# A recommender tower on one core: one-hots by single features, TensorE's program written out, and the last two chunks handled by halves

## The chip, the cores and the metric

The kernel runs on one core of a Trainium2 chip. The time is device microseconds (us) of one execution; lower is better. The engines are TensorE (PE; PEld is its weight load), VectorE (DVE), ScalarE (ACT), GpSimd (POOL) and SyncE (SP), which only issues DMAs here. "PEclk" is the granted clock of TensorE as a share of its full 2.4 GHz; 0.50 is 1.2 GHz.

## The reference

For each of 2048 samples, 26 features are looked up in tables of 128 columns, all products of pairs of these vectors (and of each with the sample's dense vector) are formed, and three layers follow. All values are fp32.

```python
e = jnp.stack([tbl_0[ids[:, 0]], ..., tbl_25[ids[:, 25]]], axis=1)      # (2048, 26, 128)
sd = jnp.einsum('bfd,bd->bf', e, dense)
ss = jnp.einsum('bfd,bgd->bfg', e, e)
z = jnp.concatenate([dense, sd, ss[:, iu, ju]], axis=1)                  # iu, ju: f < g
h = jnp.concatenate([z, dense], axis=1)
h = jnp.maximum(h @ W_top1 + b_top1, 0.0)                                # 607 -> 512
h = jnp.maximum(h @ W_top2 + b_top2, 0.0)                                # 512 -> 256
y = h @ W_top3                                                           # 256 -> 1
```

## The kernel before

The 2048 samples go in 8 chunks of 256 (`m`, buffers by `u = m % 2`), each in two halves of 128 (`q`). Every engine has its own program and they meet by semaphores.

Rows come in two ways. 17 features are gathered: GpSimd issues one indirect DMA per feature and half (`gather`, L224), 34 per chunk, into `rows[q]`; a group of four (`TGROUPS`, five groups `t` per half, the last with one gathered feature and the dense vector) may start when TensorE has transposed the same group of the chunk before. TensorE transposes each group into one of two PSUM banks (`transposes`, L584), and ScalarE copies it into `vec[u]` (`copy_transposes`). The other 9 features have tables of 1000 rows that stay in SBUF, split in two parts (`table_hi`, `table_lo`, made once at the start: `upper` on ScalarE, `split` on VectorE, L499). VectorE writes one-hots by comparing the wanted row numbers with `row_of` (`onehots`, L520): the features go in five pairs (four of two, one of one), each pair in four parts `c` of two row blocks `k`, one instruction per `c` and `k` for both features of the pair. The ring of one-hots holds the four parts of one pair. TensorE multiplies them with the tables (`look_up`, L567).

From `vec` TensorE forms all pair products of a sample, four samples side by side (`products_of`, L607; four pieces per half). ScalarE copies them into `gram` (`batch`, two per half). SP stores `gram` to memory, four strips per chunk (`store_products`, L290), and loads them back in the layout of the first layer, six blocks per chunk (`load_pairs`, L312). Then come the layers (`mlp`, h = 0 to 3: first layer in two parts L630/L634, second L641, third L646), with ScalarE's relus and copies between them (L429 to L435) and the output's DMA from ScalarE's queue (L439).

`over_chunks` runs steps 0 and 1, a hardware loop of two turns with two steps each (chunks 2 to 5), step 6 and `last_step` (chunk 7); all engines use it. TensorE's step `m` runs ten units: look-ups of chunk m+1, transposes of the next half, one piece of products of (m, q) in the first four units of each half, and in the second half the layers of chunk m-1. In `last_step` TensorE forms the products of (7, first half), then the transposes of the second half with the layers of chunk 6 between them, the products of (7, second half), and the layers of both halves. SP's `last_step` stores and loads chunk 6 whole, then the halves of chunk 7, in that order. `last_pairs` lies over `rows[0]`, which is free by then.

Of the kernel before, what the change touches and what calls it, by code (L numbers as in the profile page):

```python
# [34 lines left out]
def dlrm_tower(nc: bass.Bass, dense, ids, small_ids, tables, w_pairs, w_top1, b_top1, w_top2, b_top2, w_top3, out):  # L35
# [13 lines left out]
    V = len(ORDER)  # L49
# [61 lines left out]
    products = nc.dram_tensor("products", (NCHUNK - 1 + Q, V * W * CHUNK), fp32, kind="Internal").ap()  # L111

    ctx = ExitStack()
    with ctx:
# [74 lines left out]

        STORES = S  # L190
        LOADS = 2 * KT

        def mlp_fill(m, q):


            return MLP_FILLS * (m if q is None else m + q)
# [46 lines left out]
        def _(sp):  # L243
# [38 lines left out]
            def store_products(m, u, q):  # L282

                run, groups = (m, slice(None)) if q is None else (m + q, slice(q * SUBGROUPS, (q + 1) * SUBGROUPS))
                size = CHUNK if q is None else P
                mine = products[run, 0:V * W * size].rearrange("(a b s n) -> a b s n", a=V, b=W, s=S)

                sp.wait_ge(gram_copied, BATCHES * (Q * m + (Q if q is None else q + 1)))
                for s in range(S):
                    sp.dma_start(mine[:, :, s, :], gram[u][STRIP * s:STRIP * s + V, :, groups]).then_inc(gram_stored, 16)  # L290

            def load_pairs(m, q):

                run, size = (m, CHUNK) if q is None else (m + q, P)
                to, samples = (pairs, slice(None)) if q is None else (last_pairs, slice(q * P, (q + 1) * P))
                mine = products[run, 0:V * W * size]
                sp.wait_ge(gram_stored, 16 * STORES * (run + 1))
                if isinstance(m, int) and m == 0:
                    sp.wait_ge(ones_ready, 1)
                elif q is not None:  # L300
                    sp.wait_ge(last_ones_ready, 1)

                    sp.wait_ge(pairs_ready, 16 * LOADS * run)
                else:

                    sp.wait_ge(mlp_full, mlp_fill(m - 1, None) + 2)
                for t, blocks in enumerate(pair_blocks()):
                    r = 0
                    for start, sequences, row_step, n in blocks:
                        part = bass.AP(tensor=mine.tensor, offset=mine.offset + start * size,  # L310
                                       ap=[[size, sequences], [row_step * size, n], [1, size]])
                        sp.dma_start(to[r:r + sequences * n, t, samples], part).then_inc(pairs_ready, 16)  # L312
                        r += sequences * n
# [38 lines left out]

            def last_step(m, u):
                store_products(m - 1, 1 - u, None)
                load_pairs(m - 1, None)
                for q in range(Q):
                    store_products(m, u, q)
                    load_pairs(m, q)
# [36 lines left out]
        def _(act):  # L395
# [22 lines left out]
            def mlp(m, h, q=None):  # L418
# [6 lines left out]
                if h < 2:  # L425
                    if h == 1 and not (isinstance(m, int) and m == 0):
# [6 lines left out]
                if h == 3:  # L433
# [5 lines left out]
                    act.dma_start(out[bass.ds(at, n), :].rearrange("b o -> o b"), y[:, samples]).then_inc(y_stored, 16)  # L439
# [51 lines left out]
            act.wait_ge(y_stored, 16 * (NCHUNK - 1 + Q))  # L491

        @block.vector
        def _(dve):
# [7 lines left out]
            def onehots(m, pair, parts):  # L502
# [4 lines left out]
                for c in parts:  # L507
# [33 lines left out]
            def last_step(m, u):  # L541
                dve.wait_ge(t_full, t_fill(m, 0, NT - 1) + 1)
                dve.memset(last_pairs[:, 0, :], 1.0).then_inc(last_ones_ready, 1)

# [3 lines left out]
        def _(pe):  # L548
# [24 lines left out]
            def transposes(m, u, q, t):  # L573
# [6 lines left out]
                if not (isinstance(m, int) and m == 0 and q == 0 and t_fill(m, q, t) < BANKS):  # L580
# [6 lines left out]
            def products_of(m, u, q, piece):  # L587
# [3 lines left out]
                if piece == 0:  # L591

                    pe.wait_ge(t_copied, t_fill(m, q, NT - 1) + 1)
# [18 lines left out]
            def mlp(m, u, h, q=None):  # L612


                samples, groups, landed, mine = slice(None), slice(None), m + 1, pairs
                if q is not None:
                    mine = last_pairs
                    samples, groups, landed = slice(q * P, (q + 1) * P), slice(q * SUBGROUPS, (q + 1) * SUBGROUPS), m + 1 + q
                if h == 0:
                    if isinstance(m, int) and m == 0:  # L620
                        pe.wait_ge(w_loaded, 16 * 5)
                        pe.wait_ge(wd_ready, 1)
                    else:

                        pe.wait_ge(mlp_copied, mlp_fill(m, q))
                    pe.wait_ge(pairs_ready, 16 * LOADS * landed)
# [35 lines left out]
            def last_step(m, u):  # L662
                for piece in range(PIECES):
                    products_of(m, u, 0, piece)
                for t in range(NT):
                    transposes(m, u, 1, t)
                    if t < MLP_FILLS:
                        mlp(m - 1, 1 - u, t)
                for h in range(MLP_FILLS):
                    if h == 0:  # L670
                        for piece in range(PIECES):
                            products_of(m, u, 1, piece)
                    mlp(m, u, h, 0)
                for h in range(MLP_FILLS):
                    mlp(m, u, h, 1)
# [5 lines left out]
            over_chunks(pe, step, last_step)  # L681
# [45 lines left out]
```

## Time and profile before

| | |
|---|---|
| Median of 3 runs | 415.03 us (411.67 to 415.12) |
| The profiled execution | 414.57 us, of which the span of its instructions is 412.7 us |
| Mean granted clock of TensorE | 0.934 |
| Busy: PE, PEld | 346.8 us (84%), 310.1 us (75%) |
| Busy: POOL, ACT, DVE | 279.3 us (68%), 185.4 us (45%), 149.0 us (36%) |

All rows are of that one profiled execution; times are counted from the first instruction. A row of the timeline has start, duration, engine, line, operation, tiles (written <- read), shape and count; in brackets the idle time of the engine before it and what ended that. "issue" is time in which the engine waited for nothing that the profile shows. TensorE's matmuls are pipelined, so its busy share is no measure of its peak.

### The profile page before, as it was taken

To read this page: it belongs to the slowest core of one execution; us is meant where nothing else is said; L and a number is where in the kernel's file an instruction comes from. 1 tells how busy PE (TensorE), PEld (TensorE's weight loads), DVE (VectorE), ACT (ScalarE), POOL (GpSimd) and SP (SyncE) were. 2 spreads that over 40 slices of the span, in tenths; PEclk is the share of its full clock that TensorE was granted. 3 is DMA by queue.
4 is the path that set the end of the run, shared out by engine and by line. 5 is a ranking of instruction groups with operands and counts; after the bars stand their busy time and mean duration, and the time that the engine had idled before them with its cause. 6 is when DMAs were issued, how large, how long until landed. Compare 5 with 4: busy or idle time off the path is not lost.

```text
span 412.7 us, 13878 instructions
## 1 busy us (share of the span) xinstructions
PE 346.8 (84%) x6004; PEld 310.1 (75%) x6004; DVE 149.0 (36%) x333; ACT 185.4 (45%) x223; POOL 279.3 (68%) x280
## 2 busy tenths in 40 slices
PE   0565899987999869999995999999999999459657
PEld 0555798986888858888884998888889887347546
DVE  3487466453324513165313451355136511000000
ACT  2455145662545524466343463555356636304311
POOL 6778777777777777777777777777777777710000
PEclk9998689996999969999999799999999999959888
DMA  6999585355422665246634543257325212540020
GB/s 144 250 240 223 88 211 106 93 134 135 103 57 69 149 136 91 68 104 139 132 74 105 146 105 81 65 131 144 101 67 133 85 53 55 134 87 15 11 45 2
DMA packets 55315, 44.46 MB, mean 108 GB/s; under 512 B 34227, under 2 KB 49171, under 8 KB 55256
## 3 DMA queue, kind: packets, MB, share of 16 engines
q1 hardware_dynamic: 46534, 25.71, 29.4%
q0 software_dynamic: 8704, 17.84, 16.2%
q8 instruction: 50, 0.82, 0.8%
q14 instruction: 9, 0.07, 0.0%
q10 hardware_dynamic: 18, 0.01, 0.0%
HBM read 37.78 MB, written 5.76 MB: 105 GB/s over the span
## 4 chain that ended last, share of the span: by engine, by line
PE 47%; POOL 22%; DMA 13%; issue 11%; ACT 3%; SPq 3%; DVE 1%; POOLq 0%; ACTq 0%; DVEq 0%
POOL rows L224 22%; PE psL L567 22%; DMA rows<-in_tbl,index 9%; PE psM L634 8%; PE psG L607 5%; PE psT L584 5%; PE psM L641 4%; PE psM L630 3%; DMA products<-gram 2%; ACT vec L397 2%; SPq L312 1%; SPq L290 1%; DMA pairs<-products 1%; PE psM L646 1%; DMA rows<-products 1%
## 5 line engine op out<-in xcount | busy, mean ns | idle before, releaser
L224 POOL DMA_INDIRECT rows<-in_tbl,index x272 | 278.3, 1023 | 83.9 <-issue 80.8
L520 DVE TENSOR_SCALAR onehot<-wanted,row_of 125x512 fp32r<-125x512 int32 (+1 forms) x320 | 136.8, 477 | 191.2 <-PE psL L567 184.4
L567 PE MATMUL psL<-onehot,table_hi 125*128 125x256 f32 x576 | 157.5, 308 | 13.4 <-issue 8.8
L567 PE MATMUL psL<-onehot,table_lo 125*128 125x256 f32 x576 | 149.9, 295 | 2.1 <-issue 2.1
L567 PEld LDWEIGHTS psL<-onehot,table_hi 125*128 125x128 f32 x576 | 117.3, 204 | 18.1 <-issue 11.0
L567 PEld LDWEIGHTS psL<-onehot,table_lo 125*128 125x128 f32 x576 | 117.3, 204 | 1.1 <-issue 1.0
L397 ACT ACTIVATE vec<-psT 128x512 f32<-128x512 f32 (+1 forms) x80 | 89.3, 1116 | 57.9 <-PE psT L584 57.8
L397 ACT ACTIVATE vec<-psL 128x512 f32<-128x512 f32 (+1 forms) x40 | 44.2, 1105 | 58.2 <-PE psL L567 58.1
L584 PE MATMUL psT<-ident,rows 128*128 128x128 f32 x288 | 47.4, 284 | 25.9 <-DMA rows<-in_tbl,index 25.6
L607 PEld LDWEIGHTS psG<-vec 128*27 128x27 f32 x4096 | 46.8, 106 | 24.5 <-issue 17.9
L607 PE MATMUL psG<-vec 128*27 128x26 f32 x4096 | 56.6, 193 | 7.5 <-issue 3.9
L584 PEld LDWEIGHTS psT<-ident,rows 128*128 128x128 f32 x288 | 34.6, 145 | 28.3 <-issue 20.7
L634 PE MATMUL psM<-pairs,w1p 118*128 118x256 f32 (+1 forms) x168 | 43.0, 393 | 0.0
L634 PEld LDWEIGHTS psM<-pairs,w1p 118*128 118x128 f32 (+1 forms) x168 | 33.4, 199 | 5.3
L397 ACT ACTIVATE gram<-psG 123x416 f32<-123x416 f32 x32 | 30.5, 954 | 13.9 <-PE psG L607 13.8
L429 ACT ACTIVATE hid<-psM 128x512 f32<-128x512 f32 (+1 forms) x18 | 9.9, 550 | 55.5 <-PE psM L634 55.5
L630 PE MATMUL psM<-dense_t,w1d 128*128 128x256 f32 (+1 forms) x72 | 22.5, 399 | 13.1 <-DMA pairs<-products 9.2
L641 PE MATMUL psM<-hid,w 128*128 128x256 f32 (+1 forms) x144 | 29.8, 357 | 0.1
L641 PEld LDWEIGHTS psM<-hid,w 128*128 128x128 f32 x144 | 24.6, 190 | 3.0 <-ACT hid L429 0.4
L630 PEld LDWEIGHTS psM<-dense_t,w1d 128*128 128x128 f32 x72 | 13.6, 217 | 14.8 <-issue 13.2
L397 ACT ACTIVATE table_hi<-vec 125x1024 fp32r<-125x1024 f32 x9 | 9.6, 1067 | 15.4 <-DMA vec<-in_tbl 15.4
L431 ACT ACTIVATE hid<-psM,b 128x256 f32<-128x256 f32 (+1 forms) x9 | 4.1, 450 | 15.8 <-PE psM L641 15.8
(20 smaller groups left out, 59.0 us busy)
## 6 DMA issues: line engine op xcount, KB each, us to landing
wanted<-in_small_ids SPq DMA_DIRECT2D x32, 256.0 KB, 6.3
products<-gram SPq DMA_DIRECT2D x28, 175.5 KB
rows<-in_tbl,index POOLq DMA_INDIRECT x272, 2.6
vec<-in_tbl SPq DMA_DIRECT2D x9, 448.0 KB
pairs<-products SPq DMA_DIRECT2D x21, 104.0 KB
rows<-in_r_dense_features SPq DMA_DIRECT2D x16, 64.0 KB
wanted<-in_small_ids SPq DMA_DIRECT2D x8, 128.0 KB, 3.0
w1p<-in_W_pairs SPq DMA_DIRECT2D x1, 702.0 KB
```

The source lines that it names most:

```text
L224: pool.indirect_dma_start(out=rows[q][:, v * D:(v + 1) * D], out_offset=None, in_=tables[GATHERED[v]], in_offset=bass.IndirectOffsetOnAxis ...
L290: sp.dma_start(mine[:, :, s, :], gram[u][STRIP * s:STRIP * s + V, :, groups]).then_inc(gram_stored, 16)
L312: sp.dma_start(to[r:r + sequences * n, t, samples], part).then_inc(pairs_ready, 16)
L397: return act.activation(o, i, ACT.Copy)
L429: act.activation(hid1[:, 2 * h:2 * h + 2, samples], psM[h][:, :, samples], ACT.Relu).then_inc(mlp_copied, 1)
L520: last = dve.tensor_scalar(onehot[:, c % RING, k, 0:n, :], wanted[0:KP, slot, 0:n, :], row_of[0:KP, o:o + 1], None, ALU.is_equal)
L567: last = pe.matmul(psL[bank][:, f * CHUNK:(f + 1) * CHUNK], part[:, 2 * pair + f, o * D:(o + 1) * D], onehot[:, c % RING, k, f, :], start= ...
L584: last = pe.transpose(psT[bank][:, v % 4 * P:(v % 4 + 1) * P], rows[q][:, v * D:(v + 1) * D], ident[:, :])
L607: last = pe.matmul(psG[g][STRIP * s:STRIP * s + V, n * W:(n + 1) * W], vec[u][:, at:at + V], vec[u][:, at:at + W], start=True, stop=True)
L630: pe.matmul(to, w1d[:, j * P:(j + 1) * P], dense_t[u][:, :, groups], start=True, stop=False)
L634: last = pe.matmul(to, w1p[0:end, t, j * P:(j + 1) * P], mine[0:end, t, samples], start=False, stop=t == KT - 1)
L641: last = pe.matmul(psM[0][:, j, samples], w2[:, t, j * P:(j + 1) * P], hid1[:, t, samples], start=t == 0, stop=t == J1 - 1)
```

## The change

Four things, in one edit.

- `onehots`: one instruction for each feature, part and row block, 256 wide, in place of one for both features, 512 wide.
- TensorE's program no longer uses `over_chunks`: its steps 0 to 6 are written out, with constants in the waits. The other engines keep their loops.
- Chunk 6 is stored and loaded by halves, like chunk 7; each half has its own semaphores. SP stores and loads (6, first half) at the end of its step 6. The last half of chunk 7 is stored by two queues (strips 0 and 1 by SP, 2 and 3 by ScalarE) and loaded by two (two blocks by SP, four by ScalarE).
- The last step's order. TensorE: products of (7, first half) with the layers of (6, first half) between the pieces, all transposes and all products of the last half, then the layers of (6, second half), (7, first half) and (7, second half). VectorE copies the transposed groups 1 and 3 of the last half, ScalarE the groups 0, 2 and 4.

The diff, cut to its core:

```diff
+    WHOLE = NCHUNK - 2
...
+        def store_blocks(eng, m, u, q, strips, done):
+            run, groups = (m, slice(None)) if q is None else (WHOLE + half(m, q), slice(q * SUBGROUPS, (q + 1) * SUBGROUPS))
...
+            for s in strips:
+                eng.dma_start(mine[:, :, s, :], gram[u][STRIP * s:STRIP * s + V, :, groups]).then_inc(done, 16)
+        def load_blocks(eng, m, q, which, done):
...
+                        eng.dma_start(to[r:r + sequences * n, t, samples], part).then_inc(done, 16)
+        SP_BLOCKS = [(0, 0), (1, 0)]
+        ACT_BLOCKS = [b for b in ALL_BLOCKS if b not in SP_BLOCKS]
...
             # SP
+            def store_half(m, u, q, strips):
+                sp.wait_ge(gram_copied, BATCHES * (Q * m + q + 1))
+                store_blocks(sp, m, u, q, strips, half_stored[half(m, q)])
+            def load_half(m, q, which):
+                sp.wait_ge(half_stored[half(m, q)], 16 * STORES)
+                if m == WHOLE:
+                    sp.wait_ge(mlp_full, mlp_fill(WHOLE - 1, None) + 2)
+                else:
                     sp.wait_ge(last_ones_ready, 1)
+                load_blocks(sp, m, q, which, half_loaded[half(m, q)])
...
+                if near_end:
+                    store_half(m, u, 0, range(S))
+                    load_half(m, 0, ALL_BLOCKS)
 
             def last_step(m, u):
-                store_products(m - 1, 1 - u, None)
-                load_pairs(m - 1, None)
-                for q in range(Q):
-                    store_products(m, u, q)
-                    load_pairs(m, q)
+                store_half(m - 1, 1 - u, 1, range(S))
+                load_half(m - 1, 1, ALL_BLOCKS)
+                store_half(m, u, 0, range(S))
+                load_half(m, 0, ALL_BLOCKS)
+                store_half(m, u, 1, range(S // 2))
+                load_half(m, 1, SP_BLOCKS)
...
             # ScalarE
             def last_step(m, u):
-                for g in range(BATCHES):
-                    batch(m, u, 0, g)
-                for t in range(NT):
+                for h in range(MLP_FILLS):
+                    if h % 2 == 1:
+                        batch(m, u, 0, h // 2)
+                    mlp(m - 1, h, 0)
+                for t in range(0, NT, 2):
                     copy_transposes(m, u, 1, t)
-                    if t < MLP_FILLS:
-                        mlp(m - 1, t)
                 for g in range(BATCHES):
                     batch(m, u, 1, g)
+                act.wait_ge(gram_copied, BATCHES * Q * (m + 1))
+                store_blocks(act, m, u, 1, range(S // 2, S), half_stored[half(m, 1)])
+                for h in range(MLP_FILLS):
+                    mlp(m - 1, h, 1)
+                act.wait_ge(half_stored[half(m, 1)], 16 * STORES)
+                act.wait_ge(last_ones_ready, 1)
+                load_blocks(act, m, 1, ACT_BLOCKS, half_loaded[half(m, 1)])
                 for q in range(Q):
                     for h in range(MLP_FILLS):
                         mlp(m, h, q)
...
             # VectorE
-                    for k in range(KC):
-                        o = c * KC + k
-                        last = dve.tensor_scalar(onehot[:, c % RING, k, 0:n, :], wanted[0:KP, slot, 0:n, :],
-                                                 row_of[0:KP, o:o + 1], None, ALU.is_equal)
+                    for f in range(n):
+                        for k in range(KC):
+                            o = c * KC + k
+                            last = dve.tensor_scalar(onehot[:, c % RING, k, f, :], wanted[0:KP, slot, f, :],
+                                                     row_of[0:KP, o:o + 1], None, ALU.is_equal)
                     last.then_inc(onehot_ready, 1)
...
+                for t in range(1, NT, 2):
+                    vs = TGROUPS[t]
+                    dve.wait_ge(t_full, t_fill(m, 1, t) + 1)
+                    dve.tensor_copy(places(u, 1, vs[0], len(vs)), ...).then_inc(last_copied, 1)
...
             # TensorE
             def last_step(m, u):
-                for piece in range(PIECES):
-                    products_of(m, u, 0, piece)
+                for h in range(MLP_FILLS):
+                    products_of(m, u, 0, h)
+                    mlp(m - 1, 1 - u, h, 0)
                 for t in range(NT):
                     transposes(m, u, 1, t)
-                    if t < MLP_FILLS:
-                        mlp(m - 1, 1 - u, t)
...
+                for piece in range(PIECES):
+                    products_of(m, u, 1, piece)
+                for n, v, q in ((m - 1, 1 - u, 1), (m, u, 0), (m, u, 1)):
+                    for h in range(MLP_FILLS):
+                        mlp(n, v, h, q)
...
-            over_chunks(pe, step, last_step)
+            for m in range(NCHUNK - 1):
+                step(m, m % 2)
+            last_step(NCHUNK - 1, (NCHUNK - 1) % 2)
```

## Rows read from the trace of the kernel before

**Rows 1.** The page's chain of waits, shares of the span by engine.

```profile
PE 47%; POOL 22%; DMA 13%; issue 11%; ACT 3%; SPq 3%; DVE 1%; POOLq 0%; ACTq 0%; DVEq 0%
```

**Rows 2.** Instructions of line 224: min/median/max ns, first and last start; landing.

```profile
L224 POOL DMA_INDIRECT rows<-in_tbl,index x272: 940/947/2668, 2.9 to 362.9; - x136
...
DMA to landing us min/median/max: 2.4/2.6/8.2
```

**Rows 3.** Groups by line and shape: busy us, mean ns | idle before, what ended it.

```profile
L224 POOL DMA_INDIRECT rows<-in_tbl,index x272 | 278.3, 1023 | 83.9 <-issue 80.8 <-PE psT L584 1.8 <-DMA index<-in_ids 1.3
...
L520 DVE TENSOR_SCALAR onehot<-wanted,row_of 125x512 fp32r<-125x512 int32 x256 | 116.5, 506 | 115.5 <-PE psL L567 108.9 <-DMA wanted<-in_small_ids 5.6
L397 ACT ACTIVATE vec<-psT 128x512 f32<-128x512 f32 x64 | 78.2, 1222 | 57.9 <-PE psT L584 57.8
...
L520 DVE TENSOR_SCALAR onehot<-wanted,row_of 125x256 fp32r<-125x256 int32 x64 | 20.3, 358 | 75.7 <-PE psL L567 75.5
```

**Rows 4.** Timeline, TensorE: first transposes of (4, second half) and (7, first half).

```profile
227.46 0.84 PE L584 MATMUL psT<-ident,rows 128*128 128x128 f32 x3
...
327.57 0.66 PE L584 MATMUL psT<-ident,rows 128*128 128x128 f32 x4 [0.61 <-DMA rows<-in_tbl,index]
```

**Rows 5.** Timeline of the tail, TensorE and ScalarE.

```profile
351.59 3.03 PE L607 MATMUL psG<-vec 128*27 128x26 f32 x156 [1.23 <-ACT vec L397]
...
356.50 0.66 PE L584 MATMUL psT<-ident,rows 128*128 128x128 f32 x4
365.97 1.19 PE L630 MATMUL psM<-dense_t,w1d 128*128 128x256 f32 x2 [8.81 <-DMA pairs<-products]
...
384.17 1.98 PE L607 MATMUL psG<-vec 128*27 128x26 f32 x210 [1.48 <-ACT vec L397]
388.24 0.58 PE L607 MATMUL psG<-vec 128*27 128x26 f32 x46 [2.09 <-issue]
...
401.49 0.77 PE L630 MATMUL psM<-dense_t,w1d 128*128 128x128 f32 x2 [3.89 <-DMA rows<-products]
...
410.88 0.38 ACT L435 ACTIVATE hid<-psM 1x128 f32<-1x128 f32 x1 [0.69 <-PE psM L646]
```

**Rows 6.** Timeline, VectorE: a run of wide one-hots and two narrow ones.

```profile
178.25 3.53 DVE L520 TENSOR_SCALAR onehot<-wanted,row_of 125x512 fp32r<-125x512 int32 x8 [1.55 <-PE psL L567]
...
168.57 0.62 DVE L520 TENSOR_SCALAR onehot<-wanted,row_of 125x256 fp32r<-125x256 int32 x2 [5.08 <-PE psL L567]
```

**Rows 7.** Timeline, GpSimd: gathers beside these runs, and one beside none.

```profile
180.65 1.25 POOL L224 DMA_INDIRECT rows<-in_tbl,index  x1 [0.30 <-issue]
182.20 0.95 POOL L224 DMA_INDIRECT rows<-in_tbl,index  x1 [0.30 <-issue]
...
168.67 1.07 POOL L224 DMA_INDIRECT rows<-in_tbl,index  x1 [0.31 <-issue]
```

**Rows 8.** Line 224 by stretch: POOL busy us (count), PEclk, DMA share, GB/s.

```profile
75.00:350.00 275.00, 210.89 (x211) 0.96 0.43 103
```

**Rows 9.** Timeline, TensorE's weight loads in the start.

```profile
25.22 0.19 PEld L567 LDWEIGHTS psL<-onehot,table_hi 125*128 125x128 f32 x1 [2.99 <-DVE table_lo L499]
```

**Rows 10.** Timeline, TensorE at the loop's backward jump.

```profile
223.25 0.38 PE L567 MATMUL psL<-onehot,table_hi 125*128 125x256 f32 x1 [3.07 <-issue]
```

**Rows 11.** All engines by stretch: us, PE PEld DVE ACT POOL busy, PEclk, DMA, GB/s.

```profile
225.10:231.90 6.80, 5.89 (x86) 5.50 (x86) 1.46 (x4) 1.19 (x1) 5.28 (x6) 0.50 0.60 139
231.90:350.00 118.10, 116.05 (x2138) 103.33 (x2138) 46.14 (x108) 62.50 (x74) 90.67 (x91) 1.00 0.39 96
...
361.70:371.80 10.10, 5.83 (x14) 4.70 (x15) 0.00 (x0) 0.00 (x0) 1.81 (x2) 0.50 0.40 85
...
399.00:405.80 6.80, 4.31 (x20) 4.34 (x21) 0.00 (x0) 0.38 (x1) 0.00 (x0) 0.51 0.06 17
```

**Rows 12.** Timeline, SP: store and load of the last half.

```profile
389.77 3.50 SPq L290 DMA_DIRECT2D products<-gram  x4
395.75 3.74 SPq L312 DMA_DIRECT2D rows<-products  x6
```

More of the change, by code:

```diff
@@ L109, in following @@
         return (m, u, q + 1) if q + 1 < Q else (m + 1, 1 - u, 0)
-    products = nc.dram_tensor("products", (NCHUNK - 1 + Q, V * W * CHUNK), fp32, kind="Internal").ap()
+    WHOLE = NCHUNK - 2
+    products = nc.dram_tensor("products", (WHOLE + 2 * Q, V * W * CHUNK), fp32, kind="Internal").ap()
     ctx = ExitStack()
@@ L188, in dlrm_tower @@
         y_stored = sem("y_stored")
+        last_copied = sem("last_copied")
+        half_stored = [sem(f"half_stored{i}") for i in range(2 * Q)]
+        half_loaded = [sem(f"half_loaded{i}") for i in range(2 * Q)]
+        half_y_stored = [sem(f"half_y_stored{i}") for i in range(2 * Q)]
         STORES = S
@@ L193, in mlp_fill, with half @@
         def mlp_fill(m, q):
-            return MLP_FILLS * (m if q is None else m + q)
+            return MLP_FILLS * (m if q is None else WHOLE + half(m, q))
+        def half(m, q):
+            return Q * (m - WHOLE) + q
+        def store_blocks(eng, m, u, q, strips, done):
+            run, groups = (m, slice(None)) if q is None else (WHOLE + half(m, q), slice(q * SUBGROUPS, (q + 1) * SUBGROUPS))
+            size = CHUNK if q is None else P
+            mine = products[run, 0:V * W * size].rearrange("(a b s n) -> a b s n", a=V, b=W, s=S)
+            for s in strips:
+                eng.dma_start(mine[:, :, s, :], gram[u][STRIP * s:STRIP * s + V, :, groups]).then_inc(done, 16)
+        def load_blocks(eng, m, q, which, done):
+            run, size = (m, CHUNK) if q is None else (WHOLE + half(m, q), P)
+            to = last_pairs if isinstance(m, int) and m == NCHUNK - 1 else pairs
+            samples = slice(None) if q is None else slice(q * P, (q + 1) * P)
+            mine = products[run, 0:V * W * size]
+            for t, blocks in enumerate(pair_blocks()):
+                r = 0
+                for i, (start, sequences, row_step, n) in enumerate(blocks):
+                    if (t, i) in which:
+                        part = bass.AP(tensor=mine.tensor, offset=mine.offset + start * size,
+                                       ap=[[size, sequences], [row_step * size, n], [1, size]])
+                        eng.dma_start(to[r:r + sequences * n, t, samples], part).then_inc(done, 16)
+                    r += sequences * n
+        ALL_BLOCKS = [(t, i) for t in range(KT) for i in range(2)]
+        SP_BLOCKS = [(0, 0), (1, 0)]
+        ACT_BLOCKS = [b for b in ALL_BLOCKS if b not in SP_BLOCKS]
         block = ctx.enter_context(nc.Block())
@@ L280, in load_table @@
                     sp.dma_start(w1b, w_top1[w_top1.shape[0] - D:, :]).then_inc(staged_ready[i % STAGES], 16)
[L282 to L297, printed above, removed]
+            def store_products(m, u):
+                sp.wait_ge(gram_copied, BATCHES * Q * (m + 1))
+                store_blocks(sp, m, u, None, range(S), gram_stored)
@@ L298, in load_pairs @@
+            def load_pairs(m):
+                sp.wait_ge(gram_stored, 16 * STORES * (m + 1))
                 if isinstance(m, int) and m == 0:
                     sp.wait_ge(ones_ready, 1)
-                elif q is not None:
-                    sp.wait_ge(last_ones_ready, 1)
-                    sp.wait_ge(pairs_ready, 16 * LOADS * run)
                 else:
                     sp.wait_ge(mlp_full, mlp_fill(m - 1, None) + 2)
[L307 to L313, printed above, removed]
+                load_blocks(sp, m, None, ALL_BLOCKS, pairs_ready)
@@ L425, in mlp @@
                 if h < 2:
-                    if h == 1 and not (isinstance(m, int) and m == 0):
+                    if h == 1 and q is not None and m > WHOLE:
+                        act.wait_ge(half_y_stored[half(m - 1, q)], 16)
+                    elif h == 1 and not (isinstance(m, int) and m == 0):
                         act.wait_ge(y_stored, 16 * m)
@@ L438, in mlp @@
                     at = m * CHUNK if q is None else m * CHUNK + q * P
-                    act.dma_start(out[bass.ds(at, n), :].rearrange("b o -> o b"), y[:, samples]).then_inc(y_stored, 16)
+                    act.dma_start(out[bass.ds(at, n), :].rearrange("b o -> o b"), y[:, samples])\
+                        .then_inc(y_stored if q is None else half_y_stored[half(m, q)], 16)
             def batch(m, u, q, g):
@@ L490, in _ @@
             over_chunks(act, step, last_step)
-            act.wait_ge(y_stored, 16 * (NCHUNK - 1 + Q))
+            act.wait_ge(y_stored, 16 * WHOLE)
+            for i in range(2 * Q):
+                act.wait_ge(half_y_stored[i], 16)
         @block.vector
@@ L579, in transposes @@
                     pe.wait_ge(dense_ready[q], 16 * (m + 1))
-                if not (isinstance(m, int) and m == 0 and q == 0 and t_fill(m, q, t) < BANKS):
+                if m == NCHUNK - 1 and q == 1 and t >= BANKS:
+                    if t % 2 == 1:
+                        pe.wait_ge(last_copied, t // 2)
+                    else:
+                        pe.wait_ge(t_copied, t_fill(m, q, 0) + t // 2)
+                elif t_fill(m, q, t) >= BANKS:
                     pe.wait_ge(t_copied, t_fill(m, q, t) - BANKS + 1)
```

36 lines of the change are left out of this document (20 added, 16 removed).

## The prediction, made before the changed kernel was run

> **What bounds the kernel now.** I read the page's chain of waits first: it is shared by two owners, GpSimd's gathers and TensorE's look-ups [rows 1]. So I asked each of them whether it ever waits for the other. The gathers do not: 272 of them run from 2.9 us, the last one starts at 362.9 and ends at 363.8, and of the 83.9 us of idle time before them 80.8 is "issue", 0.30 us for each [rows 2, 3]. No gather is held by a full buffer. They are a free-running stream, and the only thing that changes its length is how long one gather takes.
>
> TensorE follows that stream. From the transposes of the second half of chunk 4 (227.5) to those of the first half of chunk 7 (327.6), 2.5 chunks, it needs 40.0 us per chunk [rows 4]; 34 gathers take 34 x 360.0 / 271 = 45.2 [rows 2]. TensorE had fallen behind in the start and closes up, and the second of these rows shows it waiting 0.61 us for a landing. So near the end the gathers set the pace, and TensorE has some 5 us per chunk in hand.
>
> Behind the loop comes a tail that is neither. From 351.6 TensorE forms products, then stands 8.81 us until the pair products of chunk 6 have come back from memory, works, stands again 3.89 us for those of the last half, and puts its last result out at 411, before the span's end at 412.7 [rows 5]. That tail of 61 us is the second place where time can be had.
>
> **The gathers (one feature per one-hot).** An undisturbed gather takes 0.945 us. While VectorE writes 512-wide one-hots there are gathers of 1.25; beside 256-wide ones I find 1.07 [rows 6, 7]. From 75 to 350 us, 211 gathers take 210.9 us [rows 8], 11.5 more than 211 x 0.945 = 199.4; over the whole kernel it is 278.3 - 257.0 = 21.3 [rows 3], the rest being in the start, where the table splits run too. I put the 11.5 down to one-hots that are under way when a gather starts. The longest hit is about 0.30 for a wide and 0.13 for a narrow one. The number of hits and their mean length both fall with that reach, so a narrow one should cost about (0.13/0.30) squared = 0.19 of a wide one; I take a quarter. With 4 wide to 1 narrow among the 246 one-hots of that stretch (197 and 49), a wide one costs 55 ns and a narrow one 14. After the change there are 443 narrow ones: 443 x 14 = 6.2 in place of 11.5, 5.3 less. In the start 64 wide ones become 128: 1.7 less. Sum 7.0; the gathers end at about 356.8. Bounds: above, 11 (the loop's whole excess goes); below, 12 later (a narrow one costs the mean 47 ns of all: 256 more x 47).
>
> The Trainium skill ("SBUF — State Buffer", section "Who interferes with whom") says that a VectorE operation in a two-port mode and a GpSimd operation exclude each other for the whole instruction. By that rule alone hits and lengths go with the instruction's duration, two narrow ones weigh 2 x 358 squared against 506 squared, which is equal, and the gain would be nil. The rows of both forms [rows 6, 7] speak for a reach that is shorter than the duration, but they are few; the rule is rival A.
>
> **What the narrow ones cost VectorE.** A pair of features took 8 x 506 ns and takes 16 x 358 [rows 3]; by start-to-start it is about 3.5 us (x8 at 178.25) against 16 x 0.27 = 4.3 (two narrow ones in 0.62, one lasting 0.35) [rows 6]. In the loop a pair is used up in some 6.5 us of TensorE's time (two units of 16 look-ups with transposes and products), and the ring holds a whole pair, so it is hidden; if VectorE fell behind, each pair would cost the difference. In the start it is not hidden: TensorE waits there for table_lo, which VectorE makes behind the one-hots [rows 9]. Three such waits move out, by about 0.4 + 0.8 + 0.4 = 1.6 us. TensorE is many us behind the gathers there and catches up later, so the end does not see it.
>
> **TensorE written out.** At the one backward jump of its loop it stands 3.07 us for nothing but issue [rows 10], and the granted clock is then 0.50 for 6.8 us [rows 11], 3.4 us lost. About 6.5 us of TensorE time go. They are worth nothing if the gathers stay as they are, because TensorE has caught up by 327.6; they are needed if the gathers get 6 us faster, for it must then arrive at chunk 7 that much earlier. The Trainium skill ("Runtime: NRT & Kernel Launch", section "Instruction fetch mechanics") says that prefetch is sequential and a taken branch breaks it; the row at 223.25 agrees, and there is only this one jump to see.
>
> **The tail, step by step.** The first transposes of chunk 7 begin at 327.6. Their gathers are numbers 239 to 242 of 272, so they come 6.2 earlier: 321.4. From there to the products of (7, first half) TensorE is full: 351.6 - 327.6 = 24.0, unchanged: 345.4. The pairs of (6, first half) are by then in place: their store follows SP's last refill at about 325, their load waits only for chunk 5's first layer (about 338), and both trips end near 345 on the old time axis.
>
> Products of (7, first half) with the layers of (6, first half) between them: 4.9 for the products (351.6 to 356.5), and for half a chunk's layers 410.9 - 401.5 = 9.4 less half of the 4.3 us under the half clock [rows 5, 11] = 7.2, of which 0.7 is waiting that the products now fill: 11.4, giving 356.8. SP stores (6, second half) and (7, first half) meanwhile; a half's store and load took 389.77 to 401.5 = 11.7 [rows 12], so the first lands near 356 and the second near 369.
>
> Transposes of the last half: the last landing is 2.6 behind the last gather's start [rows 2], 355.9 + 2.6 = 358.5, no longer late. Two banks, copied in turn by ScalarE (t = 0, 2, 4) and VectorE (1, 3). ScalarE first puts away the previous output (about 1.2), then two copies of 1.22 with 0.6 of transposes before each and a smaller last one (about 1.4): 6.2, giving 363.0. VectorE's copy of 512 columns from PSUM has no row; 0.5 (its 512-wide one-hot) to 1.22 (ScalarE's copy of the same tile) [rows 3]; I take 1.0, and it hides behind ScalarE's either way.
>
> Products of the last half: 384.2 to 388.8, 4.65 with its gap [rows 5]: 367.7. Now three halves of layers, (6, second), (7, first), (7, second), stand in a row: 3 x 7.2 = 21.6. Behind them the last half's trip is hidden: gram copied near 369, strips on two queues (3.5 of issue halves), stored near 373.5; but ScalarE issues four of the six loads only behind the layers of (6, second), so they land some 6 us after these end, against 7.2 of layers that cover it. Its relus wait behind that issue: 0.5. If the cover failed, each us late would show. Then 1.8 from the last matmul to the end [rows 5], and the clock: 4 us of idling around the transposes is like the idling before 361.7, which was followed by a half clock [rows 11]; I charge 3.2 (one stretch of 6.8 at half, as at 399; bounds 0 and 9).
>
> 363.0 + 4.65 + 21.6 + 0.5 + 1.8 + 3.2 = 394.75 of span against 412.7. The profiled execution took 414.57, 1.9 more than its span, and the median is 415.03, so it stands 0.1% below. 394.75 + 1.9 = 396.6.
>
> **Rivals.** A: the gathers do not get shorter (the rule above). Then everything starts 6.2 later and the tail alone gains: 402.8. For it: more VectorE time in all. Against: 1.07 beside 1.25. B: a narrow one-hot hits as often and as hard as an average one now: gathers end 12 later, 402.8 + 0.89 x 12 = 413.5. Against: the same rows. C, the other side: the written-out program stalls for code as at the jump, once per chunk. Three more such stalls, 6.5 each, would stand between 178 and 327.6 (the steps of chunks 3, 5 and 6); of the 118.1 us from 231.9 on TensorE is busy for 116.05 [rows 11], so some 2 us are absorbed, and TensorE becomes the bound: 402.8 + 19.5 - 2 = 420. It decides from about 4 us a stall. Against: the step of chunk 6 is written out already, and it lies in that busy stretch. D: after the transposes the clock stays at half: three halves of layers take 6.5 more each, less the 3.2 charged: 413. Against: behind them TensorE has no idle stretch over 1 us.
>
> **How the numbers follow.** Forecast 0.70; A 0.15; B 0.05; C 0.04; D 0.03; 0.03 for a better end than the range. The forecast's own range is 388 (gathers 11 earlier, no slow clock) to 401; with A it reaches 405. That leaves out about 0.15. About 1% is what a measurement of this kernel can tell from no change. Forecast, A and the better end are faster: 0.88. B and D lie within 1%: 0.08. C is slower: 0.04.
>
> **What would show it.** Mean gather near 0.995 us and the last one ending near 357; no gap like that at 223 in TensorE; no wait of TensorE on pair products in the tail; the first transposes of chunk 7 near 321 and the last products near 368. I am wrong if the gathers' mean stays at 1.02, if TensorE waits for one-hots in the loop, if the half clock covers most of the last 25 us, or if the loads that ScalarE issues arrive after the layers of (7, first half).

## The result and the profile after

The changed kernel takes 384.79 us (median of 4 runs, 383.58 to 386.78) against 415.07 for the kernel before on the same chip: ratio 0.930, 95% interval 0.923 to 0.937. The forecast was 396.6 us with a range of 388 to 405. The sign was right; the time lies 11.8 us under the forecast and 3.2 under the range. The profiled execution took 386.78 us, its span 384.9, where the prediction's sum gave 394.75: 9.85 us are to be explained.

The chain of waits, and the gathers and one-hots among the groups by line and shape (busy us, mean ns | idle before):

```profile
PE 47%; DMA 16%; POOL 13%; issue 9%; SPq 7%; ACT 5%; DVE 1%; ACTq 0%; POOLq 0%
```

```profile
L267 POOL DMA_INDIRECT rows<-in_tbl,index x272 | 261.9, 963 | 83.8 <-issue 80.2 <-PE psT L660 2.4 <-DMA index<-in_ids 1.2
...
L583 DVE TENSOR_SCALAR onehot<-wanted,row_of 125x256 fp32r<-125x256 int32 x576 | 181.8, 385 | 135.3 <-PE psL L637 129.0 <-DMA wanted<-in_small_ids 5.8
```

The gathers' share of the chain fell from 22% to 13%; a mean gather takes 963 ns, not 1023, and all of them 16.4 us less [rows 1, 3]. The narrow one-hot takes 385 ns here; the narrow ones of before took 358 [rows 3]. The gathers' instructions (min/median/max ns, first and last start):

```profile
L267 POOL DMA_INDIRECT rows<-in_tbl,index x272: 940/945/1959, 2.8 to 346.4; - x136
```

The last one starts 16.5 us earlier [rows 2]. The timeline of TensorE from chunk 7 on, with the output's last ScalarE step:

```profile
315.09 0.60 PE L660 MATMUL psT<-ident,rows 128*128 128x128 f32 x4
...
339.57 0.99 PE L687 MATMUL psG<-vec 128*27 128x26 f32 x64 [1.24 <-ACT vec L444]
...
349.30 1.09 PE L660 MATMUL psT<-ident,rows 128*128 128x128 f32 x8
351.76 1.07 PE L660 MATMUL psT<-ident,rows 128*128 128x128 f32 x8 [1.38 <-ACT vec L444]
353.75 0.41 PE L660 MATMUL psT<-ident,rows 128*128 128x128 f32 x2 [0.92 <-ACT vec L444]
355.14 1.88 PE L687 MATMUL psG<-vec 128*27 128x26 f32 x140 [0.98 <-issue]
358.52 1.62 PE L687 MATMUL psG<-vec 128*27 128x26 f32 x116 [1.50 <-issue]
360.06 0.80 PE L713 MATMUL psM<-dense_t,w1d 128*128 128x128 f32 x2
...
368.46 0.49 PE L713 MATMUL psM<-dense_t,w1d 128*128 128x128 f32 x2
...
375.62 0.49 PE L713 MATMUL psM<-dense_t,w1d 128*128 128x128 f32 x2
...
382.89 0.38 ACT L485 ACTIVATE hid<-psM 1x128 f32<-1x128 f32 x1 [0.69 <-PE psM L729]
```

Both waits for pair products of [rows 5] (8.81 and 3.89 us) are gone, and no gap like [rows 10] is left. The half clock covers one stretch of the tail (columns as in [rows 11]):

```profile
354.80:361.40 6.60, 4.77 (x262) 4.62 (x263) 0.00 (x0) 1.99 (x3) 0.00 (x0) 0.51 0.12 33
```

Before chunk 7 the waits have changed owners. TensorE's longest waits between 75 and 350 us (in total, times, longest), before:

```profile
PE psT L584 <- DMA rows<-in_tbl,index: 10.3, 5, 4.8
...
PE psM L630 <- DMA pairs<-products: 0.4, 1, 0.4
```

After, the waits for rows are down to 3.3 us, and those for pair products are new:

```profile
PE psM L713 <- DMA pairs<-products: 4.2, 5, 2.3
PE psT L660 <- DMA rows<-in_tbl,index: 3.3, 3, 2.6
PE psG L687 <- ACT vec L444: 1.2, 1, 1.2
```

### The profile page after: what moved, and what is told of

It reads as the page before. It is cut to its first block, busy times and chain, and to the rows that moved or that the text cites. A ratio compares the mean times of both kernels' runs of the same rounds, so it can differ in the third digit from the quotient of the medians.

```text
span 384.9 us, 14149 instructions
## 1 busy us (share of the span) xinstructions
PE 335.4 (87%) x6056; PEld 301.3 (78%) x6056; DVE 196.3 (51%) x591; ACT 184.8 (48%) x226; POOL 262.9 (68%) x280
## 4 chain that ended last, share of the span: by engine, by line
PE 47%; DMA 16%; POOL 13%; issue 9%; SPq 7%; ACT 5%; DVE 1%; ACTq 0%; POOLq 0%
PE psL L637 17%; POOL rows L267 13%; PE psM L717 10%; DMA pairs<-products 6%; PE psG L687 6%; DMA products<-gram 6%; PE psM L724 6%; PE psM L713 4%; DMA rows<-in_tbl,index 4%; PE psT L660 4%; SPq L218 3%; SPq L233 3%; ACT vec L444 3%; ACT gram L444 1%; PE psM L729 1%
## 5 line engine op out<-in xcount | busy, mean ns | idle before, releaser
L267 POOL DMA_INDIRECT rows<-in_tbl,index x272 | 261.9, 963 | 83.8 <-issue 80.2
L583 DVE TENSOR_SCALAR onehot<-wanted,row_of 125x256 fp32r<-125x256 int32 x576 | 181.8, 385 | 135.3 <-PE psL L637 129.0
L637 PE MATMUL psL<-onehot,table_hi 125*128 125x256 f32 x576 | 150.8, 299 | 13.5 <-issue 8.4
L637 PE MATMUL psL<-onehot,table_lo 125*128 125x256 f32 x576 | 143.3, 286 | 0.0
L637 PEld LDWEIGHTS psL<-onehot,table_hi 125*128 125x128 f32 x576 | 112.0, 194 | 16.9 <-issue 8.8
L637 PEld LDWEIGHTS psL<-onehot,table_lo 125*128 125x128 f32 x576 | 112.0, 195 | 0.3 <-issue 0.2
L444 ACT ACTIVATE vec<-psT 128x512 f32<-128x512 f32 (+1 forms) x78 | 87.5, 1121 | 44.0 <-PE psT L660 43.3
L660 PE MATMUL psT<-ident,rows 128*128 128x128 f32 x288 | 45.5, 277 | 20.5 <-DMA rows<-in_tbl,index 18.2
L717 PE MATMUL psM<-pairs,w1p 117*128 117x256 f32 (+3 forms) x192 | 44.2, 367 | 0.2 <-issue 0.2
L717 PEld LDWEIGHTS psM<-pairs,w1p 117*128 117x128 f32 (+1 forms) x192 | 35.4, 201 | 5.0 <-issue 0.4
```

The lines of the kernel that those rows point to most:

```text
L267: pool.indirect_dma_start(out=rows[q][:, v * D:(v + 1) * D], out_offset=None, in_=tables[GATHERED[v]], in_offset=bass.IndirectOffsetOnAxis ...
L444: return act.activation(o, i, ACT.Copy)
L583: last = dve.tensor_scalar(onehot[:, c % RING, k, f, :], wanted[0:KP, slot, f, :], row_of[0:KP, o:o + 1], None, ALU.is_equal)
L637: last = pe.matmul(psL[bank][:, f * CHUNK:(f + 1) * CHUNK], part[:, 2 * pair + f, o * D:(o + 1) * D], onehot[:, c % RING, k, f, :], start= ...
L660: last = pe.transpose(psT[bank][:, v % 4 * P:(v % 4 + 1) * P], rows[q][:, v * D:(v + 1) * D], ident[:, :])
L717: last = pe.matmul(to, w1p[0:end, t, j * P:(j + 1) * P], mine[0:end, t, samples], start=False, stop=t == KT - 1)
```

## The experiments

### The three parts, alone and in pairs

N is the narrow one-hots, U TensorE's program written out, T the halves with the new last step. Theory 1 is the prediction's: up to the first transposes of chunk 7 the later of gathers and TensorE decides, N moves the gathers and U TensorE, and T takes its gain behind that point in any company.

N alone, on the kernel before:

```diff
-                    for k in range(KC):
-                        o = c * KC + k
-                        last = dve.tensor_scalar(onehot[:, c % RING, k, 0:n, :], wanted[0:KP, slot, 0:n, :],
+                    for f in range(n):
+                        for k in range(KC):
+                            o = c * KC + k
+                            last = dve.tensor_scalar(onehot[:, c % RING, k, f, :], wanted[0:KP, slot, f, :],
```

> The kernel before with one edit: one-hots by single features (256 wide). Theory 1 (the width alone frees the gathers): mean gather about 0.963 us as in the changed kernel, last gather starts near 346 to 348; TensorE still has its loop's jump and the old tail of 85 us from the first transposes of chunk 7 to the end, so these transposes start near 318 to 322 and the time is 404 to 409. Rival (the gathers got shorter because TensorE's written-out program makes VectorE's runs fall differently): mean gather stays at 0.99 to 1.02, last start 355 to 363, time 410 to 415.

U alone, on the kernel before:

```diff
-            over_chunks(pe, step, last_step)
+            for m in range(NCHUNK - 1):
+                step(m, m % 2)
+            last_step(NCHUNK - 1, (NCHUNK - 1) % 2)
```

> The kernel before with TensorE's steps written out and nothing else. Theory 1 (before the tail the later of gathers and TensorE decides): the jump's 4.5 us of standing go, but the gathers keep their length (mean 1.02), TensorE waits for their landings instead, and the time stays within 1% of before, 411 to 416. Rival (written-out code is worth its 5 to 6 us in any company): 408.

N and U, both of these edits on the kernel before:

> The kernel before with narrow one-hots and TensorE's steps written out, the old tail kept. Theory 1 (the time before the tail is the later of two lines, the gathers and TensorE, and without the jump TensorE can follow the faster gathers): first transposes of chunk 7 near 315, time 400 to 403, 3 to 6 less than with narrow one-hots alone. Rival (writing TensorE's program out is worth nothing in any case): equal to narrow one-hots alone within 1 us.

T alone: the changed kernel with the first edit undone and the second too (its waits then ask `isinstance(m, int)`, as the loop's `m` is a register):

> The changed kernel with wide one-hots and with TensorE's loop: of the change only the halves and the order of the last step are left. Theory 1: as with wide one-hots and the written-out program, since the gathers decide: 400 to 403. Rival (parts add up whatever the company): 401.3 + 5.5 = 407.

U and T: the changed kernel with the first edit undone.

> The changed kernel with wide one-hots (512) put back. Theory 1: mean gather back at about 1.02 us, last gather near 363, first transposes of chunk 7 near 327, and only the tail's gain is left: 397 to 402. Rival (the tail alone makes the result, the gathers matter little): below 392.

N and T: the changed kernel with TensorE back in `over_chunks`.

> The changed kernel with TensorE's hardware loop put back (all else as changed). Theory 1: gathers stay at 0.963 us, TensorE loses 6 to 7 us at the jump near 212, of which its few waits behind it (some 3 us) give back a part: 387 to 391. Rival (the loop costs nothing, since the gathers set the pace): 384 to 386.

Measured. The mean gather, the start of chunk 7's first transposes (on TensorE) and the rest of the span behind it are of the profiled execution; "excess" is the sum of what the gathers that start between 75 and 350 us take beyond 0.945 us each, and "hits" how many of them take over 30 ns beyond it.

| parts | median us | ratio (95%) | mean gather ns | excess us | hits | first T of chunk 7 | rest |
|---|---|---|---|---|---|---|---|
| none | 413.9 to 415.1 | | 1023 | 11.6 | 67 | 327.6 | 85.1 |
| U | 415.97 | 1.002 (0.998 to 1.007) | 1018 | 10.1 | 54 | 326.5 | 87.9 |
| N | 406.30 | 0.982 (0.977 to 0.988) | 959 | 1.2 | 14 | 321.0 | 84.9 |
| T | 400.06 | 0.961 (0.953 to 0.969) | 1019 | 11.2 | 60 | 327.0 | 70.6 |
| U, T | 401.27 | 0.971 (0.965 to 0.977) | 1030 | 12.3 | 66 | 332.6 | 69.4 |
| N, U | 400.88 | 0.970 (0.964 to 0.975) | 961 | 0.5 | 9 | 312.9 | 85.6 |
| N, T | 390.44 | 0.944 (0.938 to 0.949) | 962 | 1.0 | 12 | 320.5 | 68.7 |
| N, U, T | 384.79 | 0.930 (0.923 to 0.937) | 963 | 0.6 | 8 | 315.1 | 69.8 |

The six times all lie where theory 1 expected them. One row does not: with U and T the first transposes of chunk 7 start at 332.6 us, expected near 327, in a profiled execution that was the longest of its four (403.93). The last column splits cleanly: 85 to 88 us without T, 69 to 71 with it, so T is worth 14.5 to 18.5 us of span whatever stands before. The other column shows the two lines. With wide one-hots U is worth nothing, because TensorE then waits for rows instead, 20.3 us in place of the 10.3 of before. Its waits from 75 to 350 us, with U alone:

```profile
PE psT L584 <- DMA rows<-in_tbl,index: 20.3, 10, 5.0
```

With narrow ones the gathers are ahead, and it is TensorE that comes late: with N alone its first transposes of chunk 7 start 12.5 us behind the end of their gathers (308.5), with N and U 3.6 behind theirs (309.3). What N alone lacks is the jump. TensorE's timeline with N alone, the two rows with an idle time from 212 to 222 us:

```profile
218.26 0.58 PE L568 MATMUL psL<-onehot,table_hi 125*128 125x256 f32 x1 [2.70 <-DVE onehot L521]
...
221.53 0.37 PE L568 MATMUL psL<-onehot,table_lo 125*128 125x256 f32 x1 [0.99 <-issue]
```

The first of them is put down to one-hots, but their run ended at 217.28, a microsecond earlier; with N and U neither gap is there. With N alone the granted clock is 0.50 from 218.2 to 224.9, 3.4 us lost; with N and U it is 1.00 from 57 to 343. Standing and clock make 7.1 of the 8.1 us by which chunk 7's transposes start earlier (321.0 to 312.9); the edit also puts constants into TensorE's waits, and what that is worth was not tried apart. So U is worth 5.4 us beside N (406.30 to 400.88) and 5.7 beside N and T (390.44 to 384.79), and nothing without N. One by one the parts give -7.6, +1.0 and -14.9 us against the kernel before of their own call, -21.5 in all; together -30.3.

### What one-hots cost the gathers: the width, or the pattern

The excess in the loop fell from 11.6 us to 0.6, where the prediction had 6.2. Theory 1 here: a one-hot costs by its length, only more steeply than I took it. Theory 2: what decides is how a run of one-hots falls against the gathers' period of 0.945 + 0.30 = 1.25 us. Four cuts of the 512 columns of a pair, on the changed kernel:

```diff
-                    for f in range(n):
+                    cuts = [0, 448, 512] if n == 2 else [0, 256]
+                    for a0, a1 in zip(cuts, cuts[1:]):
...
-                            last = dve.tensor_scalar(onehot[:, c % RING, k, f, :], wanted[0:KP, slot, f, :],
+                            last = dve.tensor_scalar(onehot[:, c % RING, k, 0:n, :].rearrange("p f s -> p (f s)")[:, a0:a1],
+                                                     wanted[0:KP, slot, 0:n, :].rearrange("p f s -> p (f s)")[:, a0:a1],
```

> The changed kernel, but a pair's one-hot of 512 columns is cut at 448: one of 448 and one of 64. Read from it: the mean gather from 75 to 350 us and its excess over 0.945 us, 11.6 us with one of 512 and 0.6 with two of 256. Theory 1 (a one-hot costs by its length, so the excess falls in the order of the widths): 6 to 10 us, mean gather 0.975 to 0.993, total time 390 to 400. Theory 2 (what decides is how a run of one-hots falls against the gathers' period of 1.25 us, and width only sets that): no order; under 3 us, mean under 0.96, is as likely as over 10.

> The same with the cut at 384: one of 384 and one of 128. Theory 1: 3 to 7 us, mean gather 0.959 to 0.978, and less than with the cut at 448. Theory 2: no order; more than with the cut at 448, or about as little as with two of 256 (under 1.5 us), would show it.

> The same in three parts, 172, 170 and 170. Theory 1: at most the 0.6 us of two parts, mean gather 0.945 to 0.949. Theory 2: can be more than with two parts, 2 us or over (mean 0.954 or more). VectorE has a third more instructions, about 3 x 0.21 us in place of 2 x 0.27 for a part of a pair, still under TensorE's 6.5 us for a pair: total time 383 to 388.

> The same in four parts of 128. Theory 1: 0 to 0.6 us, mean gather at most 0.948. Theory 2: can be 2 us or over. VectorE takes about 32 x 0.18 = 5.9 us for a pair, near the 6.5 us in which TensorE uses it up, so TensorE may wait for one-hots: total time 384 to 395.

| cut | excess us | hits | mean hit ns | mean gather ns | time us |
|---|---|---|---|---|---|
| 512 (rest as in the change) | 12.3 | 66 | 185 | 1030 | 401.27 |
| 448 + 64 | 5.2 | 41 | 130 | 977 | 389.75 |
| 384 + 128 | 5.4 | 44 | 126 | 970 | 392.98 |
| 256 + 256 (changed kernel) | 0.6 | 8 | 92 | 963 | 384.79 |
| 172 + 170 + 170 | 6.6 | 99 | 68 | 998 | 394.59 |
| 4 x 128 | 2.0 | 24 | 88 | 979 | 390.12 |

(The first row is U and T from above; the four new times are of one run each.) By itself the excess repeats well: 10.1 to 12.3 us in the four runs with 512-wide one-hots, 0.5 to 1.3 in the six with 256. Theory 1 falls with the two finest cuts: it had at most 0.6 us for each, and they cost 6.6 and 2.0; the 171-wide pieces cost ten times what the 256-wide ones do, and the kernel with them takes 394.59 us where 383 to 388 was expected. The cuts at 448 and 384 cost the same and alone would not tell the theories apart: 5.2 lies just under theory 1's 6 to 10, 5.4 within its 3 to 7. The length of one hit does fall with the width, roughly (185 ns at 512, 68 at 171); the number of hits follows no order, and it decides.

The trace of before shows where a hit arises. Of its gathers from 75 to 350 us, all 67 that are hit end 0.12, 0.42 or 0.82 us (within 0.02) after the end of a one-hot, while of the 62 gathers beside one-hots that were not delayed only 10 do. So a gather is held at three points of its course, by what is left of the one-hot running there, and not only by one that is under way when it starts. The gather of [rows 7] that starts at 180.65 ends at 181.89, 0.12 us behind this one-hot:

```profile
181.30 0.47 DVE L520 TENSOR_SCALAR onehot<-wanted,row_of 125x512 fp32r<-125x512 int32 x1
```

Two timelines show how that goes on through a run. Three parts of about 171, gathers and a run of one-hots:

```profile
178.00 1.01 POOL L267 DMA_INDIRECT rows<-in_tbl,index  x1 [0.30 <-issue]
179.31 1.01 POOL L267 DMA_INDIRECT rows<-in_tbl,index  x1 [0.30 <-issue]
180.62 1.02 POOL L267 DMA_INDIRECT rows<-in_tbl,index  x1 [0.30 <-issue]
...
177.88 8.00 DVE L584 TENSOR_SCALAR onehot<-wanted,row_of 125x172 fp32r<-125x172 int32 x36 [0.56 <-PE psL L639]
```

The changed kernel, the same:

```profile
182.19 0.94 POOL L267 DMA_INDIRECT rows<-in_tbl,index  x1 [0.30 <-issue]
183.44 0.94 POOL L267 DMA_INDIRECT rows<-in_tbl,index  x1 [0.30 <-issue]
...
182.20 2.56 DVE L583 TENSOR_SCALAR onehot<-wanted,row_of 125x256 fp32r<-125x256 int32 x8 [0.66 <-PE psL L637]
```

At 171 the one-hots follow each other every 0.22 us ((8.00 - 0.30) / 35) and the gathers every 1.31 to 1.32, which is six of these: every gather of the run is delayed by the same 0.07 us. In the changed kernel the gathers keep 1.25 us, and four one-hots go to one of them: VectorE is held instead. Three of the four follow at 0.26 us, as two narrow ones of before did (0.27, [rows 6]); the one under way when the gather ends (183.14) is stretched, and the next starts 0.45 us behind its start. On average that makes 0.31 ((2.56 - 0.385) / 7).

```profile
182.73 0.53 DVE L583 TENSOR_SCALAR onehot<-wanted,row_of 125x256 fp32r<-125x256 int32 x1
```

From 75 to 350 us 98 gathers of the changed kernel end inside a one-hot stretched in this way (over 0.42 us, the median is 0.34), and 8 are hit; with 171-wide pieces 21 end inside a stretched one (over 0.38, median 0.30), and 99 are hit. In both, the two engines run in step, and one of them pays. For the wide one-hot, and the cuts at 448 and 384, I found no such simple ratio, and why a run settles into one step or another stays open.

### Two more steps

The waits for pair products in the loop: SP's load of them set ahead of its refill and its row numbers.

```diff
-                refill(m, u, 0)
...
-                if has_next(0, more):
-                    replace_wanted(m + 1, 0)
...
+                refill(m, u, 0)
+                if has_next(0, more):
+                    replace_wanted(m + 1, 0)
```

> The changed kernel with SP's loads of the pair products placed ahead of the refill of the dense rows and ids and of the first wanted rows in each step. Theory: TensorE's waits on pair products in the loop (4.2 us in five places, and the half clock behind two of them) end 1 to 2 us earlier, and as TensorE and the gathers are both near the limit, 0 to 3 us are won: 382 to 385. Rival (SP's head now waits for the stores, the refills come late and TensorE or the gathers wait for them): 387 or more.

390.77 us, ratio 0.939 (0.932 to 0.947): the time is the rival's, but not for the reason that it gave. TensorE's waits from 75 to 350 us:

```profile
PE psT L660 <- DMA rows<-in_tbl,index: 6.5, 1, 6.5
PE psG L687 <- issue: 3.3, 2, 2.0
PE psL L637 <- issue: 2.0, 1, 2.0
PE psM L713 <- DMA pairs<-products: 1.7, 1, 1.7
```

The waits for pair products fell from 4.2 us to 1.7, and the transposes of the next rows once waited 6.5. The gathers did not come late for it: beside that wait they keep their 1.25 us, and the last one starts at 347.5 (346.4 in the change). It was a landing that came late: the gather to which the wait is put down starts at 101.44, and the wait ends at 115.94. The DMA queues from 102.5 to 108 us (packets, MB, share of the 16 engines):

```profile
q1 hardware_dynamic: 447, 0.43, 74.4%
q0 software_dynamic: 1, 0.00, 0.0%
```

q0 carries the gathers' rows, q1 what SP issues: in these 5.5 us SP's transfers ran and the rows stood still. The moved load lies right ahead of the refills and the wanted rows there; that this crowd held the rows back is likely, not shown. The wait and the half clock behind it (0.50 from 115 to 120 us) stand for most of the loss: chunk 7's first transposes start at 320.1 us, 5.0 later than in the change. What held TensorE in the three waits for nothing ("issue", 1.3 to 2.0 us each) stays open.

The fill of the last step: the transposes of the last half between the layers of (6, first half), ScalarE's copies with them.

```diff
                 for h in range(MLP_FILLS):
                     products_of(m, u, 0, h)
                     mlp(m - 1, 1 - u, h, 0)
-                for t in range(NT):
-                    transposes(m, u, 1, t)
+                    transposes(m, u, 1, h)
+                transposes(m, u, 1, NT - 1)
```

> The changed kernel with the transposes of the last half's groups 0 to 3 each placed behind one part of the layers of (6, first half), where their rows have landed, and ScalarE's copies with them; only group 4 is left behind the layers. Theory: of the 5.8 us from the first of these transposes to the last products some 3.3 are standing for copies, which the layers now cover: 3 to 4 less than the changed kernel, 381 to 382. Rival (the copies hold up ScalarE's relus and the products' copies, so nothing is won): 385.

382.45 us (381.91 to 386.40), ratio 0.919 (0.912 to 0.925); theory 381 to 382. It is the fastest kernel here; its interval overlaps that of the change (0.923 to 0.937), so the 2.3 us between the medians are likely, not shown. The profiled execution was its slowest. Its longest waits of TensorE from 75 to 350 us, and its products of the last half on the timeline:

```profile
PE psM L713 <- DMA pairs<-products: 7.2, 5, 2.4
```

```profile
353.95 1.91 PE L687 MATMUL psG<-vec 128*27 128x26 f32 x140 [1.61 <-DVE vec L611]
358.44 1.60 PE L687 MATMUL psG<-vec 128*27 128x26 f32 x116 [2.58 <-issue]
```

From the products of (7, first half) (340.91) to these it takes 13.0 us, in the change 355.14 - 339.57 = 15.6; the gap inside them grew from 1.50 to 2.58 and took part of that back.

## Why the prediction was right in sign and wrong in size

The 9.85 us, term by term: 321.4 - 315.1 = 6.3 before the first transposes of chunk 7, and 73.35 - 69.8 = 3.55 behind them.

- **The failed step: a narrow one-hot costs a quarter of a wide one, so the gathers get 7.0 us shorter.** They are 16.4 shorter: 11.0 of it in the loop (11.6 to 0.6, forecast 5.3), the rest in the start (9.7 to 4.3, forecast 1.7). The step took hits as falling at random, so that a shorter reach gives fewer and shorter ones. The widths show that their number does not follow the reach (24 at 128, 99 at 171, 8 at 256), and the two timelines that it follows the step in which the two engines run. The range's upper bound, "the loop's whole excess goes", left out the start; beyond it lay another 5.4.
- **TensorE as second line: right.** The prediction said that U is worth nothing if the gathers stay and is needed if they get faster. U alone 1.002; beside N 5.4 us. It had about 6.5 for the jump. With gathers 16 us faster TensorE is the later line: its first transposes of chunk 7 start 5.4 us after the end of their gathers, of which the landing explains 2.6 - 0.95 = 1.7 [rows 2]. So only 12.5 of the gathers' 16.4 us arrived there (327.6 to 315.1).
- **What TensorE then met was not foreseen**: 4.2 us of waits for pair products in the loop, which were hidden while rows were late (0.4 before). The three start waits for `table_lo` were foreseen at +1.6 and came at +3.0: 3.32, 4.24 and 4.00 us below, against 2.75, 2.91 and 2.85 before. VectorE's slower pace beside gathers (0.31 us for a one-hot on average, taken as 0.27) fits that; it was not tried apart.

```profile
25.58 0.38 PE L637 MATMUL psL<-onehot,table_hi 125*128 125x256 f32 x1 [3.32 <-DVE table_lo L561]
34.25 0.55 PE L637 MATMUL psL<-onehot,table_hi 125*128 125x256 f32 x1 [4.24 <-issue]
44.13 0.44 PE L637 MATMUL psL<-onehot,table_hi 125*128 125x256 f32 x1 [4.00 <-issue]
```

- **The layers and products from 339.6: 9.7 us, forecast 11.4.** The products had been charged 4.9 from [rows 5], with the waits of that place in it; filled in between layers, four pieces cost what is left of 9.7 after the 7.2 of the layers, 2.5.
- **Transposes 5.84, forecast 6.2; products 4.92, forecast 4.65.** The VectorE copy without a row (taken 1.0, bounds 0.5 to 1.22) measured 1.17 and stayed hidden, as did the last half's store and load: TensorE waits for no pair products in the tail. Two stretches came out longer: 24.5 from the first transposes to the products (24.0), 2.1 from the last layers to the end (1.8).
- **Three halves of layers: 8.40, 7.16, 7.16, forecast 7.2 each with 0.5 for late relus and 3.2 for the clock.** The size of one half was right. The relus cost nothing that shows. The one stretch at half clock came where it was expected but lay mostly over the products, which took 0.27 more than forecast. The first half of the layers took 8.40 - 7.16 = 1.24 more than the others, 0.76 of it up to 361.82, about where the half clock ends, and 0.48 behind, around 0.21 us of standing for nothing but issue. So the clock cost some 1.0, at most 1.5, in place of 3.2.
- **Rival A, from the Trainium skill** ("SBUF — State Buffer", section "Who interferes with whom"): by whole durations the gain would be nil. That the two engines hold each other up agrees with the runs, in both directions (a gather of 1.01 beside 171-wide pieces, a one-hot of 385 ns where it had 358). That they exclude each other for the whole instruction does not: beside one gather of the changed kernel three one-hots of four keep their 0.26 us. Nor does the sum of durations decide: VectorE spends more time on one-hots after (181.8 us against 116.5 + 20.3 [rows 3]), and N alone gives 0.982.
- **Rival C did not come**: in the four kernels of the table with U no wait of TensorE for nothing but issue between 75 and 350 us is longer than 0.7 us, and the 2.70 + 0.99 us at the jump are there with N alone and gone with N and U. The rule of the Trainium skill on taken branches ("Runtime: NRT & Kernel Launch", section "Instruction fetch mechanics"), that they break the sequential prefetch, agrees with that. Rivals B and D did not come either.

## What to carry to other kernels

Where two engines hold each other up, don't scale the loss by the length of the instructions: look in the trace for the points at which one waits for the other's end and for how the two repeat against each other, and try several cuts, as a third of the width cost ten times what a half did here. A bound that "all of the excess goes" must count the excess of every stretch. When a stream gets faster, list what the engine behind it was waiting under: here a jump and the pair products came out, and with the jump left in, 5.4 of the 12.5 us before the tail would not have come (320.5 against 315.1).

## What the runs showed of the hardware that was not expected

- A gather that a 512-wide one-hot delays ends 0.12, 0.42 or 0.82 us (within 0.02) after the end of a one-hot: 67 of 67 hits before, 66 of 66 with U and T, 60 of 60 with T alone.
- A gather on GpSimd and a run of VectorE one-hots fall into step: six 171-wide pieces to a gather that grows from 0.945 to 1.01 us, or four 256-wide ones to an undisturbed gather, one of the four stretched from 0.34 to 0.53 us.
- From 102.5 to 108 us of the kernel with the early load, the gathers' DMA queue moved 1 packet while SP's moved 447.
- At a backward jump TensorE stood 2.70 + 0.99 us (N alone); with N and T the same two gaps are 2.76 and 1.30.
